# Attention and mixture of experts on one core: x2 transposes beside the shift rows, front stages moved, experts a beat later

## The chip, the cores and the metric

One NeuronCore of one Trainium2 chip runs the whole kernel. The metric is the device time of one execution, in microseconds (us): the median of three runs of the kernel before, compared with the same for the changed kernel. The profile is of one further execution.

## The reference

Eight batches of 256 rows with 128 features, all in float32:

```python
def reference(x, ctx, Wq, bq, Wk, bk, Wv, bv, Wo, bo, Wr, br, W1, b1, W2, b2):
    # x, ctx: (8, 256, 128); 16 heads of 8; 8 experts of 256
    q, k, v = heads(layernorm(x) @ Wq + bq), heads(ctx @ Wk + bk), heads(ctx @ Wv + bv)
    x = x + merge(softmax(q @ k.T / sqrt(8)) @ v) @ Wo + bo
    n = layernorm(x)
    top_p, top_i = top_k(softmax(n @ Wr + br), 2)
    cw = sum(one_hot(top_i, 8) * top_p[..., None], axis=-2)
    h = relu(einsum('bsh,ehd->bsed', n, W1) + b1)
    y = einsum('bsed,edh->bseh', h, W2) + b2
    return x + einsum('bseh,bse->bsh', y, cw)
```

## The kernel before

The work is one pipeline over eight batches, written out in **beats**. `BEATS = 4`: a new batch enters every four beats. Each of the five instruction streams (TensorE, VectorE, ScalarE, GpSimd and SyncE, which issues most DMAs) is a loop `for t in beats`, and in beat t it does, in a fixed order, the stages that are due. A constant says in which beat of a batch a stage is due: stage S of batch n in beat 4n + S (lines 32 to 35). `at`, `later` (batches 4 to 7, whose S may be negative: they are prepared while earlier batches run), `before_last` (batches 0 to 6), `early` (batches 1 to 3, prepared in beats 0 to 3) and `late` (one beat more for batches 4 to 7) pick the batch. Nothing but semaphores joins the streams: an instruction waits until what it needs is counted, and everything behind it on its engine waits too.

The stages of a batch, with their beats before the change:

- front, for batches 4 to 7: loads of context (-10) and x (-13), statistics of x on VectorE (STATS, -10), the inverse root on GpSimd and xn on ScalarE (NORM, -9), transposes of xn and context on TensorE with their copy inT (IN_T, -7), projections of q, k and v (PROJECT, -6), their copies, the split of q and k into a high and a low part (low on GpSimd, `query_key_low`), and six or seven DMAs that stack the parts in Qs and Ks (STACK, -5);
- 0 to 3, MAXIMA: TensorE makes the scores of four heads a beat for their maxima (L1389), VectorE reduces them (`maxima`, L997); in beats 1 and 3 GpSimd splits eight of them (`split_maxima`), and in beats 2 and 4 (SHIFTS) TensorE transposes them, ScalarE copies them out of the PSUM bank misc (`take_shift`) and a DMA puts them into Qs as shift rows;
- 3 to 6, SCORES: the scores again with the shift (L1383), the exponentials (`exponentials`, L797); 4 to 7, VALUES: the product with v (L1358); 7, HEADS, and 8, CONTEXT: transposes, division (`heads` on VectorE), output projection, residual and statistics (`residual`), the root, and x2n on ScalarE at the end of its beat 8 (for batch 0 after the first exponentials of beat 9, L901);
- 9, X2_T and ROUTER: `x2_transposes` on TensorE between the two runs of scores, two copies on ScalarE (`take_x2`), the low part on GpSimd (`x2_low`), the router's matmul after the second run of scores, then `top_two`, `rank` and `choose` on VectorE, `router_exp` on ScalarE and `combine_weights` on GpSimd; 10, COMBINED: the weights are transposed and copied (`store_weights`), stored to DRAM and loaded back broadcast into cw_b (`broadcast_weights`, 256 KB and 768 KB);
- 11 to 14, HIDDEN: four of sixteen hidden tiles a beat (three matmuls each, L1324), gated on VectorE (`gate`, L1010), split by ScalarE (`first_part`) and GpSimd (`second_part`, on VectorE for odd tiles after beat 31); 12 to 15, DOWN: four tiles a beat of the second product (three matmuls each, L1337); 14, BIAS2; 16, OUT. For batches 4 to 7 each of these comes one beat later (`LATE = 4`).

The scores for maxima, the hidden tiles and the v projection take turns in three PSUM banks (`turn_order`, `turn_taken`): a new user waits until VectorE or ScalarE has read what stood there three turns before. All small transposes and products share the PSUM bank misc; `take_bank` makes TensorE wait until the last users of it have been copied. The last batch's stages after its heads stand in `ending`, at fixed beats counted from ENDING = 35 and between the expert tiles; their beats don't depend on X2_T or HIDDEN.

At the start GpSimd also splits off the low parts of the expert weights (`weights_low`, beats 6 to 9, two parts a beat) from what ScalarE rounds (`weights_high`, beats 5 to 8), and in beat 7 (FOLD_BIAS) adds a bias to the x of four batches. W2 and W1 are loaded into cw_b's two halves: W2 at once, W1 in four parts in beats 4 to 7, each behind a wait for exponentials (L551 to L553). In beats 8 to 10 TensorE runs two empty matmuls (`keep_busy`).

Of the kernel before, what the change touches and what calls it, by code (L numbers as in the profile page):

```python
# [8 lines left out]
ACT = mybir.ActivationFunctionType  # L9
AX = mybir.AxisListType  # L10

B, S, D = 8, 256, 128
H, DK = 16, 8
E, DF = 8, 256
P = 128
NT = S // P
TILES = E * DF // P
# [11 lines left out]

STATS, NORM, IN_T, PROJECT, STACK, LOAD_CTX, LOAD_X, ADD_BIAS = -10, -9, -7, -6, -5, -10, -13, -6
MAXIMA, SHIFTS, SCORES, VALUES = 0, (2, 4), 3, 4
HEADS, CONTEXT, X2_T, ROUTER, COMBINED = 7, 8, 9, 9, 10
HIDDEN, DOWN, BIAS2, OUT = 11, 12, 14, 16

EARLY = 4

# [11 lines left out]
LAST = B - 1  # L50
PICK_STEPS = 2
SPLITS, SPLIT_HI_FROM, SPLIT_LO_FROM = 4, 5, 6
BIAS_SUM, FOLD_BIAS, LOAD_W1 = range(3, 7), 7, 4
BUSY_IDENT, BUSY_LOADS, BUSY_STACK, BUSY_BEATS = 6, 4, 8, 2


# [13 lines left out]
def at(t, beat):  # L70


    n, over = divmod(t - beat, BEATS)
    return Batch(n) if over == 0 and 0 <= n < B else None


def before_last(t, beat):


    b = at(t, beat)  # L80
    return b if b and b.n < B - 1 else None
# [112 lines left out]
def xattn_moe(nc, x, ctx_in, Wq, bq, Wk, bk, Wv, bv, Wo, bo, Wr, br, W1, b1, W2, b2, out):  # L194
    es = ExitStack()
    with es:
# [255 lines left out]
        def _(sp):  # L452
# [30 lines left out]
            def load_small():  # L483
                sp.dma_start(wo[:, :], Wo).then_inc(wtail_loaded, 16)
                sp.dma_start(bo_b[:, 0, :], bo.broadcast_to([P, D])).then_inc(wtail_loaded, 16)
                sp.dma_start(bv_col[:, :], bv.rearrange("o d -> d o")).then_inc(bv_loaded, 16)
                sp.dma_start(br_b[:, 0, :], br.broadcast_to([P, E])).then_inc(wtail_loaded, 16)
                sp.dma_start(wr[:, :], Wr).then_inc(wtail_loaded, 16)

            def load_down():  # L490
                sp.dma_start(w2_in, W2).then_inc(w2_loaded, 16)
# [1 line left out]
                for k in range(2):  # L493
                    sp.dma_start(b2_in[k * E:(k + 1) * E, :], b2).then_inc(w2_loaded, 16)

            def load_hidden(k):
                rows = slice(k * TILES // SPLITS, (k + 1) * TILES // SPLITS)
                sp.dma_start(w1_in[:, rows, :], W1[:, rows, :]).then_inc(w1_loaded, 16)

            def stack(b):  # L500


                if b.n >= QK_BUFS:
                    sp.wait_ge(s_ready, H // 2 * (b.n - QK_BUFS + 1))
                    sp.wait_ge(zero_rows_ready, 1)
                    sp.dma_start(Qs[b.buf][3::4, :, :].bitcast(F32), zero_rows[:, :, :]).then_inc(stacked[b.buf], 16)
                else:
                    sp.wait_ge(q_rows_ready, b.n + 1)
                    sp.wait_ge(k_rows_ready, b.n + 1)
                sp.wait_ge(qk_hi_ready, 2 * b.n)  # L510
                stack_whole(Qs, q_hi, (0, 1), b.buf, b.par)
                stack_whole(Ks, k_hi, (0, 2), b.buf, b.par)
                sp.wait_ge(qk_lo_ready, 2 * b.n)
                stack_whole(Qs, q_lo, (2,), b.buf, b.par)
                stack_whole(Ks, k_lo, (1,), b.buf, b.par)
# [27 lines left out]
            load_down()  # L543
            stack(Batch(1))
            stack(Batch(2))
            for t in beats:
                if t == SCORES + 2:

                    sp.wait_ge(p_ready, HG + 1)
                    stack(Batch(EARLY - 1))  # L550
                if 0 <= t - LOAD_W1 < SPLITS:  # L551
                    sp.wait_ge(p_ready, QUAD * (t - SCORES))
                    load_hidden(t - LOAD_W1)  # L553
                b = late(t, OUT)
                if b:
                    sp.wait_ge(out_ready, b.n + 2)
                    sp.dma_start(out[:, b.rows(), :], x_all[:, b.rows(), :]).then_inc(stored, 16)
                b = later(t, LOAD_CTX)
                if b:

                    sp.wait_ge(inT_ps, b.n - 1)
                    load_context(b, c_loaded)
                b = later(t, STACK)
                if b:
                    stack(b)
                for half in range(2):
                    b = at(t, SHIFTS[half])
                    if b and b.n >= FIRST_SHIFTS:
                        shift(b, half)
                b = at(t, COMBINED)  # L570
                if b:
                    broadcast_weights(b)
                b = later(t, LOAD_X)
                if b:
                    if b.n > EARLY:
                        sp.wait_ge(stat_ready[0], b.n)
                    load_x(b, x_loaded)
            sp.wait_ge(stored, 16 * B)

# [182 lines left out]
        def _(act):  # L762
# [11 lines left out]

            def take_shift(b, half):
                act.wait_ge(shift_ps[half], b.n + 1)
                act.activation(shift_rows[:, half, :], misc[0:2 * HG, half * S:half * S + S], ACT.Copy).then_inc(shift_ready[half], 1)
                if b.n < FIRST_SHIFTS:
                    g = group_of(b, half)
                    act.wait_ge(shift_ready[half], b.n + 1)  # L780
                    act.dma_start(Qs[b.buf][64 * g + 3:64 * g + 64:16, :, :].bitcast(F32),
                                  shift_rows[:, half, :].bitcast(F32)).then_inc(shifts_in[half], 16)
# [394 lines left out]
        def _(pe):  # L1177
# [10 lines left out]
            def take_bank(*uses):  # L1188
                for before, of in last_use:
                    pe.wait_ge(*taken[before](of))  # L1190
                last_use[:] = uses

            def transpose(dst, src):
                return pe.transpose(dst, src, ident[0:src.shape[0], 0:src.shape[0]])  # L1194

            def shift_transposes(b, half):
                pe.wait_ge(parts_ready[half], b.n + 1)
                for t in range(NT):
                    last = transpose(misc[0:2 * HG, half * S + t * P:half * S + (t + 1) * P],
                                     negm_parts[:, half, t, :, :, :].rearrange("p b a q -> p (b a q)").bitcast(F32))  # L1200
                last.then_inc(shift_ps[half], 1)

# [62 lines left out]
                last.then_inc(v_ps, 1)  # L1265

            def x2_transposes(b):
                take_bank(("x2T", b))
                pe.wait_ge(x2n_ready, NT * b.n + NT)
                for t in range(NT):  # L1270
                    last = transpose(misc[:, t * P:(t + 1) * P], x2n[:, t, :])
                last.then_inc(x2T_ps, 1)
# [196 lines left out]
            for t in beats:  # L1469
# [4 lines left out]
                if v:  # L1474
                    values(v, vq)
                uses = [(name, of) for name, of in (("ctxT", before_last(t, CONTEXT)), ("shift1", at(t, SHIFTS[1])),
                                                    ("cwT", before_last(t, COMBINED)), ("shift0", at(t, SHIFTS[0]))) if of]
                if uses:
                    take_bank(*uses)
                b = at(t, SHIFTS[1])  # L1480
# [2 lines left out]
                b = before_last(t, CONTEXT)  # L1483
                if b:
                    context_transposes(b)
                b = at(t, SHIFTS[0])
                if b:
                    shift_transposes(b, 0)
# [3 lines left out]
                b = late(t, OUT)  # L1492
                if b and t <= ENDING:
                    out_transposes(b)
                b = before_last(t, X2_T)
                if b:
                    x2_transposes(b)
                b = early(t, 1)
                if b:
                    query_key(b)  # L1500
# [86 lines left out]
```

## Time and profile before

| | us |
|---|---|
| median of 3 runs (264.34 to 266.52) | 264.89 |
| the profiled execution | 266.29 |
| its span, first to last instruction | 264.5 |
| TensorE / VectorE / ScalarE / GpSimd busy | 233.3 / 191.0 / 181.8 / 158.9 |
| mean granted TensorE clock | 0.973 |

The profiled execution is 1.4 us longer than the median of the other runs, and lies within their spread; 1.8 us of it lie outside its span. Matmuls overlap in the records, so TensorE's busy time is more than its work. "negm<-turn_bank" names an instruction by what it writes and reads, L997 by its line, and "<-" behind a wait names what ended it. A beat is found in the timeline by the first matmul of L1383 or L1389 of a new group; beat 0 begins at 13.53 us, beat 34 at 217.78.

### The profile page before, as it was taken

To read this page: it belongs to the slowest core of one execution; us is meant where nothing else is said; L and a number is where in the kernel's file an instruction comes from. 1 tells how busy PE (TensorE), PEld (TensorE's weight loads), DVE (VectorE), ACT (ScalarE), POOL (GpSimd) and SP (SyncE) were. 2 spreads that over 40 slices of the span, in tenths; PEclk is the share of its full clock that TensorE was granted. 3 is DMA by queue.
4 is the path that set the end of the run, shared out by engine and by line. 5 is a ranking of instruction groups with operands and counts; after the bars stand their busy time and mean duration, and the time that the engine had idled before them with its cause. 6 is when DMAs were issued, how large, how long until landed. Compare 5 with 4: busy or idle time off the path is not lost.

```text
span 264.5 us, 6241 instructions
## 1 busy us (share of the span) xinstructions
PE 233.3 (88%) x2188; PEld 181.6 (69%) x2188; DVE 191.0 (72%) x482; ACT 181.8 (69%) x453; POOL 158.9 (60%) x335
## 2 busy tenths in 40 slices
PE   6785886959889999999999999998999999988994
PEld 6663453536567777777777777776767767987993
DVE  7577567654687778777877687888787576786993
ACT  4377366775887879777967797685877687474651
POOL 6677505497367866776667666751776455365351
PEclk9999799895999999999999999999999999999999
DMA  5467117000350043113410441032005002000200
GB/s 176 139 203 228 49 48 227 11 5 20 129 195 5 20 180 128 45 21 133 158 38 1 93 175 62 0 87 103 0 5 160 6 21 74 11 0 25 79 22 20
DMA packets 15679, 20.49 MB, mean 77 GB/s; under 512 B 2640, under 2 KB 12832, under 8 KB 15520
## 3 DMA queue, kind: packets, MB, share of 16 engines
q1 hardware_dynamic: 14704, 19.63, 23.1%
q10 hardware_dynamic: 944, 0.46, 0.6%
q8 instruction: 18, 0.29, 0.5%
q14 instruction: 13, 0.11, 0.1%
HBM read 11.89 MB, written 1.11 MB: 49 GB/s over the span
## 4 chain that ended last, share of the span: by engine, by line
PE 51%; ACT 21%; DVE 12%; issue 6%; POOL 5%; DMA 4%; ACTq 1%; POOLq 0%
PE turn_bank L1324 11%; PE y_bank L1337 9%; PE s_bank L1383 8%; ACT probs L797 7%; PE o_bank L1358 6%; PE misc L1194 5%; DVE negm L997 4%; ACT g_hi L773 4%; DMA Qs<-shift_rows 3%; DVE g_t L1010 3%; ACT x2n L767 3%; PE y_bank L1309 2%; PE o_bank L1337 2%; PE turn_bank L1389 1%; DVE stats L987 1%
## 5 line engine op out<-in xcount | busy, mean ns | idle before, releaser
L997 DVE TENSOR_REDUCE negm<-turn_bank 128x2 f32<-128x512 f32 x128 | 82.5, 687 | 43.6 <-PE turn_bank L1389 43.3
L678 POOL TENSOR_TENSOR g_lo<-g_t,g_hi 128x256 fp32r<-128x256 f32 x104 | 74.5, 745 | 24.4 <-ACT g_hi L773 24.3
L797 ACT ACTIVATE probs<-s_bank 128x512 f32<-128x512 f32 x128 | 68.8, 589 | 12.5 <-PE s_bank L1383 11.2
L773 ACT ACTIVATE g_hi<-g_t 128x256 fp32r<-128x256 f32 x128 | 51.2, 416 | 34.5 <-DVE g_t L1010 33.8
L1010 DVE SCALAR_TENSOR_TENSOR g_t<-turn_bank,b_neg,cw_b 128x256 f32<-128x256 f32 x128 | 56.2, 477 | 9.8 <-PE turn_bank L1324 9.0
L1383 PE MATMUL s_bank<-Qs,Ks 32*128 32x256 f32 x256 | 35.0, 337 | 12.0 <-ACT probs L797 6.3
L1324 PE MATMUL turn_bank<-x2T_hi,w_hi 128*128 128x256 f32 x128 | 41.2, 322 | 4.1 <-DVE g_t L1010 3.6
L1383 PEld LDWEIGHTS s_bank<-Qs,Ks 32*128 32x128 f32 x256 | 21.1, 190 | 27.4 <-ACT probs L797 14.7
L1358 PE MATMUL o_bank<-probs,v_pad 128*32 128x256 f32 x512 | 36.3, 403 | 0.0
L1324 PE MATMUL turn_bank<-x2T_lo,w_hi 128*128 128x256 f32 x128 | 35.8, 279 | 0.0
L1324 PE MATMUL turn_bank<-x2T_hi,w_lo 128*128 128x256 f32 x128 | 35.8, 279 | 0.0
L1389 PE MATMUL turn_bank<-Ks,Qs 32*128 32x256 f32 x256 | 33.5, 325 | 1.2 <-DMA Qs<-q_hi 0.7
L1337 PE MATMUL y_bank<-g_hi,w_lo 128*128 128x256 f32 x112 | 31.8, 284 | 0.7 <-DVE g_lo L1072 0.7
L1337 PE MATMUL y_bank<-g_lo,w_hi 128*128 128x256 f32 x112 | 31.4, 280 | 0.0
L1337 PE MATMUL y_bank<-g_hi,w_hi 128*128 128x256 f32 x112 | 31.4, 280 | 0.0
L1324 PEld LDWEIGHTS turn_bank<-x2T_hi,w_hi 128*128 128x128 f32 x128 | 24.1, 188 | 9.5 <-DVE g_t L1010 6.0
L1324 PEld LDWEIGHTS turn_bank<-x2T_lo,w_hi 128*128 128x128 f32 x128 | 24.2, 189 | 0.0
L1324 PEld LDWEIGHTS turn_bank<-x2T_hi,w_lo 128*128 128x128 f32 x128 | 24.1, 188 | 0.0
L639 POOL CAST negm_parts<-negm 128x16 fp32r<-128x16 f32 x16 | 3.7, 231 | 31.8 <-DVE negm L997 31.8
L1389 PEld LDWEIGHTS turn_bank<-Ks,Qs 32*128 32x128 f32 x256 | 21.2, 190 | 2.2 <-DVE negm L997 1.0
L1337 PEld LDWEIGHTS y_bank<-g_hi,w_lo 128*128 128x128 f32 x112 | 21.0, 188 | 1.2 <-DVE g_lo L1072 0.9
L1358 PEld LDWEIGHTS o_bank<-probs,v_pad 128*32 128x32 f32 x512 | 13.8, 113 | 10.7 <-issue 1.6
(171 smaller groups left out, 420.0 us busy)
## 6 DMA issues: line engine op xcount, KB each, us to landing
cw_b<-cw_scratch SPq DMA_DIRECT2D x6, 768.0 KB, 5.7
cw_b<-cw_scratch SPq DMA_DIRECT2D x10, 256.0 KB, 3.9
Ks<-k_hi SPq DMA_DIRECT2D x16, 128.0 KB, 2.1
Qs<-q_hi SPq DMA_DIRECT2D x14, 128.0 KB, 2.2
x_all<-in_x_dram SPq DMA_DIRECT2D x8, 128.0 KB, 3.2
Ks<-k_lo SPq DMA_DIRECT2D x8, 128.0 KB, 2.1
Qs<-q_lo SPq DMA_DIRECT2D x8, 128.0 KB, 2.1
cw_b<-in_L_ffn_W_dram SPq DMA_DIRECT2D x1, 1024.0 KB
```

Of the source, the lines that this page charges most:

```text
L678: pool.tensor_tensor(g_lo[:, n % G_BUFS, :], g_t[:, n % G_BUFS, :], g_hi[:, n % G_BUFS, :].bitcast(F32), ALU.subtract).then_inc(g_lo_ready ...
L767: act.activation(dst[:, t, :], x_all[:, NT * b.n + t:NT * b.n + t + 1, :], ACT.Identity, bias=nmr[:, ln, t:t + 1], scale=rstd[:, ln, t:t + ...
L773: act.activation(g_hi[:, n % G_BUFS, :], g_t[:, n % G_BUFS, :], ACT.Copy).then_inc(g_hi_ready, 1)
L797: act.activation(probs[:, h % P_BUFS, :, :], s_bank[h % 2][:, :, :], ACT.Exp, scale=EXP_SCALE).then_inc(p_ready, 1)
L997: dve.tensor_reduce(negm[:, b.par, :, maxima_head(b, h)], scores_bank(b, h), AX.X, ALU.max, negate=True).then_inc(negm_ready, 1)
L1010: dve.scalar_tensor_tensor(g_t[:, n % G_BUFS, :], hidden_bank(b, n), b1_neg[:, n:n + 1], cw_b[:, b.par, e, :], op0=ALU.max, op1=ALU.mult)\
L1194: return pe.transpose(dst, src, ident[0:src.shape[0], 0:src.shape[0]])
L1324: last = pe.matmul(hidden_bank(b, n), w[:, n, :], xT[:, b.par, :], start=k == 0, stop=k == 2)
L1337: last = pe.matmul(y_of(b), w[:, n, :], g[:, n % G_BUFS, :], start=n == 0 and k == 0, stop=n == TILES - 1 and k == 2)
L1358: last = pe.matmul(o_bank[cols, g, :], padded[:, head // 2, 16 * j:16 * j + 32], probs[:, n % P_BUFS, k, :], start=j == 0 and k == 0, stop ...
L1383: last_s = pe.matmul(s_bank[j][:, t, :], Ks[s.buf][rows, quad, t * P:(t + 1) * P], Qs[s.buf][rows, quad, :], start=True, stop=True)
L1389: last_m = pe.matmul(scores_bank(m, k + j)[:, t, :], Qs[m.buf][rows, quad, t * P:(t + 1) * P], Ks[m.buf][rows, quad, :], start=True, stop= ...
```

## The change

Front stages (batches 4 to 7): statistics, root, and input transposes come 2, 2 and 3 beats earlier, projection and stacking 2, the context's load 3. The load of x keeps its beat, is now one beat ahead of its use, and for batch 4 moves into the first loads. The x2 transposes and the router come one beat later and now share their beat with the first half's shift rows: that half moves to the other half of misc, x2T is added to the uses that `take_bank` takes together, and `x2_transposes` follows the context's transposes in the stream. COMBINED, HIDDEN, DOWN, BIAS2 and OUT are one beat later, so the experts of batches 0 to 3 come one beat behind their old place (for batches 4 to 7 the extra beat of `late` stays, so they stand two behind the plain count); LAST_BEAT grows by one. ENDING stays. W1 is loaded in four transfers at once after batch 2's stack, without the waits.

```diff
--- before.py
+++ after.py
@@ -29,10 +29,10 @@
 
 
 
-STATS, NORM, IN_T, PROJECT, STACK, LOAD_CTX, LOAD_X, ADD_BIAS = -10, -9, -7, -6, -5, -10, -13, -6
+STATS, NORM, IN_T, PROJECT, STACK, LOAD_CTX, LOAD_X, ADD_BIAS = -12, -11, -10, -8, -7, -13, -13, -6
 MAXIMA, SHIFTS, SCORES, VALUES = 0, (2, 4), 3, 4
-HEADS, CONTEXT, X2_T, ROUTER, COMBINED = 7, 8, 9, 9, 10
-HIDDEN, DOWN, BIAS2, OUT = 11, 12, 14, 16
+HEADS, CONTEXT, X2_T, ROUTER, COMBINED = 7, 8, 10, 10, 11
+HIDDEN, DOWN, BIAS2, OUT = 12, 13, 15, 17
 
 EARLY = 4
 
@@ -50,7 +50,7 @@
 LAST = B - 1
 PICK_STEPS = 2
 SPLITS, SPLIT_HI_FROM, SPLIT_LO_FROM = 4, 5, 6
-BIAS_SUM, FOLD_BIAS, LOAD_W1 = range(3, 7), 7, 4
+BIAS_SUM, FOLD_BIAS = range(3, 7), 7
 BUSY_IDENT, BUSY_LOADS, BUSY_STACK, BUSY_BEATS = 6, 4, 8, 2
 
 
@@ -486,6 +486,7 @@
                 sp.dma_start(bv_col[:, :], bv.rearrange("o d -> d o")).then_inc(bv_loaded, 16)
                 sp.dma_start(br_b[:, 0, :], br.broadcast_to([P, E])).then_inc(wtail_loaded, 16)
                 sp.dma_start(wr[:, :], Wr).then_inc(wtail_loaded, 16)
+                load_x(Batch(EARLY), x_loaded)
 
             def load_down():
                 sp.dma_start(w2_in, W2).then_inc(w2_loaded, 16)
@@ -493,9 +494,10 @@
                 for k in range(2):
                     sp.dma_start(b2_in[k * E:(k + 1) * E, :], b2).then_inc(w2_loaded, 16)
 
-            def load_hidden(k):
-                rows = slice(k * TILES // SPLITS, (k + 1) * TILES // SPLITS)
-                sp.dma_start(w1_in[:, rows, :], W1[:, rows, :]).then_inc(w1_loaded, 16)
+            def load_hidden():
+                for k in range(SPLITS):
+                    rows = slice(k * TILES // SPLITS, (k + 1) * TILES // SPLITS)
+                    sp.dma_start(w1_in[:, rows, :], W1[:, rows, :]).then_inc(w1_loaded, 16)
 
             def stack(b):
 
@@ -543,14 +545,12 @@
             load_down()
             stack(Batch(1))
             stack(Batch(2))
+            load_hidden()
             for t in beats:
                 if t == SCORES + 2:
 
                     sp.wait_ge(p_ready, HG + 1)
                     stack(Batch(EARLY - 1))
-                if 0 <= t - LOAD_W1 < SPLITS:
-                    sp.wait_ge(p_ready, QUAD * (t - SCORES))
-                    load_hidden(t - LOAD_W1)
                 b = late(t, OUT)
                 if b:
                     sp.wait_ge(out_ready, b.n + 2)
@@ -571,9 +571,8 @@
                 if b:
                     broadcast_weights(b)
                 b = later(t, LOAD_X)
-                if b:
-                    if b.n > EARLY:
-                        sp.wait_ge(stat_ready[0], b.n)
+                if b and b.n > EARLY:
+                    sp.wait_ge(stat_ready[0], b.n)
                     load_x(b, x_loaded)
             sp.wait_ge(stored, 16 * B)
 
@@ -774,7 +773,7 @@
 
             def take_shift(b, half):
                 act.wait_ge(shift_ps[half], b.n + 1)
-                act.activation(shift_rows[:, half, :], misc[0:2 * HG, half * S:half * S + S], ACT.Copy).then_inc(shift_ready[half], 1)
+                act.activation(shift_rows[:, half, :], misc[0:2 * HG, S:2 * S], ACT.Copy).then_inc(shift_ready[half], 1)
                 if b.n < FIRST_SHIFTS:
                     g = group_of(b, half)
                     act.wait_ge(shift_ready[half], b.n + 1)
@@ -1196,7 +1195,7 @@
             def shift_transposes(b, half):
                 pe.wait_ge(parts_ready[half], b.n + 1)
                 for t in range(NT):
-                    last = transpose(misc[0:2 * HG, half * S + t * P:half * S + (t + 1) * P],
+                    last = transpose(misc[0:2 * HG, S + t * P:S + (t + 1) * P],
                                      negm_parts[:, half, t, :, :, :].rearrange("p b a q -> p (b a q)").bitcast(F32))
                 last.then_inc(shift_ps[half], 1)
 
@@ -1265,7 +1264,8 @@
                 last.then_inc(v_ps, 1)
 
             def x2_transposes(b):
-                take_bank(("x2T", b))
+                if b.n == LAST:
+                    take_bank(("x2T", b))
                 pe.wait_ge(x2n_ready, NT * b.n + NT)
                 for t in range(NT):
                     last = transpose(misc[:, t * P:(t + 1) * P], x2n[:, t, :])
@@ -1474,7 +1474,8 @@
                 if v:
                     values(v, vq)
                 uses = [(name, of) for name, of in (("ctxT", before_last(t, CONTEXT)), ("shift1", at(t, SHIFTS[1])),
-                                                    ("cwT", before_last(t, COMBINED)), ("shift0", at(t, SHIFTS[0]))) if of]
+                                                    ("cwT", before_last(t, COMBINED)), ("shift0", at(t, SHIFTS[0])),
+                                                    ("x2T", before_last(t, X2_T))) if of]
                 if uses:
                     take_bank(*uses)
                 b = at(t, SHIFTS[1])
@@ -1483,6 +1484,9 @@
                 b = before_last(t, CONTEXT)
                 if b:
                     context_transposes(b)
+                b = before_last(t, X2_T)
+                if b:
+                    x2_transposes(b)
                 b = at(t, SHIFTS[0])
                 if b:
                     shift_transposes(b, 0)
@@ -1492,9 +1496,6 @@
                 b = late(t, OUT)
                 if b and t <= ENDING:
                     out_transposes(b)
-                b = before_last(t, X2_T)
-                if b:
-                    x2_transposes(b)
                 b = early(t, 1)
                 if b:
                     query_key(b)
```

## Rows read from the trace of the kernel before

**Rows 1.** The page, part 1: busy us (share of the span) and instructions per engine.

```profile
PE 233.3 (88%) x2188; PEld 181.6 (69%) x2188; DVE 191.0 (72%) x482; ACT 181.8 (69%) x453; POOL 158.9 (60%) x335
```

**Rows 2.** Stretches: length, busy us (instructions) of each engine, granted clock, DMA share, GB/s.

```profile
53.89:61.82 7.93, 5.68 (x47) 4.22 (x47) 4.45 (x19) 4.98 (x14) 6.63 (x12) 0.82 0.01 2
61.82:68.37 6.55, 6.20 (x50) 3.70 (x49) 3.23 (x8) 3.85 (x9) 4.84 (x11) 0.70 0.10 24
74.17:80.90 6.73, 6.26 (x66) 4.77 (x65) 5.77 (x16) 4.87 (x13) 4.35 (x9) 1.00 0.44 139
155.73:179.44 23.71, 22.58 (x240) 17.41 (x239) 18.65 (x47) 17.81 (x45) 16.40 (x33) 1.00 0.27 80
179.44:204.74 25.30, 23.02 (x239) 17.56 (x238) 20.40 (x51) 18.39 (x47) 14.45 (x30) 1.00 0.19 55
204.74:223.00 18.26, 17.39 (x166) 13.47 (x165) 11.55 (x35) 14.04 (x37) 9.29 (x20) 1.00 0.05 13
228.75:244.82 16.07, 14.32 (x112) 13.21 (x111) 12.31 (x40) 9.21 (x28) 8.99 (x19) 1.00 0.04 11
248.64:251.79 3.15, 3.15 (x29) 3.04 (x27) 2.87 (x7) 2.20 (x6) 1.91 (x3) 1.00 0.00 0
```

**Rows 3.** The view of waits: who waited <- for whom: us in total, times, longest.

```profile
DVE negm L997 <- PE turn_bank L1389: 43.3, 54, 3.0
```

**Rows 4.** The same view, the four beats 16 to 19.

```profile
101.42:108.07 6.65, 6.47 (x67) 4.98 (x66) 6.08 (x16) 4.78 (x13) 4.37 (x9) 1.00 0.50 161
108.07:115.82 7.75, 6.94 (x67) 5.48 (x66) 5.65 (x20) 5.91 (x18) 5.78 (x14) 1.00 0.01 2
115.82:122.79 6.97, 6.97 (x71) 5.64 (x71) 4.97 (x12) 5.22 (x13) 5.87 (x10) 1.00 0.14 35
122.79:128.56 5.77, 5.59 (x61) 4.37 (x60) 4.33 (x8) 5.51 (x14) 3.13 (x9) 1.00 0.49 193
```

**Rows 5.** The chain that ended last, in order of time: start us, us, what.

```profile
40.99 3.60 DMA Qs<-shift_rows
...
108.67 0.86 ACT x2n L767 x2
109.53 0.97 ACT probs L797 x2
...
111.36 1.29 DVE negm L997 x2
...
113.95 0.49 DVE g_t L1010
...
115.46 0.44 PE misc L1194 x4
...
121.55 0.86 PE misc L1251 x4
122.42 0.44 PE turn_bank L1263 x4
```

**Rows 6.** Timeline, 50 to 64 us: GpSimd, then ScalarE and TensorE (start us, us, operation).

```profile
50.13 2.78 POOL L673 TENSOR_TENSOR x_all<-x_all,bo_b 128x256 f32<-128x256 f32 x4 [0.61 <-DVE bo_b L1164]
...
56.70 2.49 POOL L624 TENSOR_TENSOR w_lo<-cw_b,w_hi 128x512 fp32r<-128x512 f32 x2
...
61.44 0.73 POOL L649 TENSOR_TENSOR rsum_e<-psum_e,minus_one 128x2 f32<-128x2 f32 x1 [0.63 <-ACT pexp L828]
...
63.46 0.22 POOL L664 TENSOR_TENSOR cw<-cw,cw_hi 128x16 f32<-128x16 f32 x1
...
56.78 0.88 ACT L767 ACTIVATE x2n<-x_all,nmr,rstd 128x128 f32<-128x128 f32 x2 [1.02 <-POOL nmr L605]
...
57.80 0.41 PE L1194 MATMUL misc<-ident,x2n 128*128 128x128 f32 x2 [2.17 <-ACT x2n L767]
```

**Rows 7.** DMA issues: KB each, median us from issue to landing.

```profile
x_all<-in_x_dram SPq DMA_DIRECT2D x8, 128.0 KB, 3.2
...
Qs<-zero_rows SPq DMA_DIRECT2D x4, 128.0 KB, 6.0
```

## Prediction

> **What bounds the kernel now.** I read the page's busy shares first [rows 1]: no engine is idle for long, and TensorE at 88% looks like the bound. It is not quite one. Its matmuls overlap in the records (29 of them fit into 3.15 us of a stretch without a gap, 0.11 us apiece [rows 2], while each is shown with more), so a busy share near 90% still holds gaps. The view of waits says where they are [rows 3]: VectorE waits 43.3 us for the scores of the maxima that TensorE makes, and TensorE makes those beside the scores that follow on ScalarE's exponentials. The engines wait for each other in a ring, inside every beat.
>
> Next I read beats. A beat begins where the first matmul of L1383 or L1389 of a new group starts; by that the beats 16, 17, 18 and 19 take 6.65, 7.75, 6.97 and 5.77 us, together 27.14 us for one batch [rows 4], and the groups of four before and after them agree closely. I call a beat by its place in the group of four: A (16, 20, ...), B, C and D. The chain in order of time shows what sets each [rows 5]. In B: x2n ends late in ScalarE's queue (108.67 + 0.86), so the first exponentials start 1.4 us into the beat; the second maxima end at 112.65, the router's work on VectorE fills 112.65 to 113.95 (1.30 us), the first gate frees a bank, and TensorE ends with the transposes of the next inputs (0.44). In C the chain is TensorE itself, up to the projections at 121.55 (0.86 + 0.44 = 1.30 us). In A and D it changes hands. B has the most waiting: matmuls run in 6.94 of its 7.75 us, in C in all of 6.97. Over the batch they run in 25.98 of 27.14 us, and the records show them long; I put TensorE's own work at 25, an estimate, so that no reordering can win more than about 2 us a batch.
>
> At the front there is one special place. GpSimd works 2.78 us on four bias sums from 50.13 on, 2.5 us on two parts of weights (w_lo), 1.35 us on the root, and only then gives batch 0's nmr, just before 56.78; x2n follows for 0.88, and TensorE stands 2.17 us until 57.80 for the x2 transposes [rows 6]. Beat 9 (53.89 to 61.82) takes 7.93 us with no expert in it, and right after the stall the granted clock is 0.70 over beat 10, so part of it ran at 1.2 in place of 2.4 GHz [rows 2].
>
> **The change part by part, against the profiled execution** (266.29 us for a span of 264.5; the median of the three runs is 264.89, so I take the difference over to that).
>
> *The x2 transposes one beat later.* At beat 9 TensorE no longer waits 2.17 us, nor for the copies and the router behind them. ScalarE does still wait: x2n of batch 0 stands ahead of the second exponentials in beat 9, and the change leaves it there. x2n ends at 57.7, a pair of exponentials takes 1.0 [rows 5], and beat 10 could start at 58.7 in place of 61.82: 3.1 us early. What is late next is GpSimd. Its queue then holds w_lo to 59.2, batch 5's root (1.4, moved here from beat 11), the split of the maxima (0.5), the q and k low parts of batch 4 (two of the size of a bias sum, 2.78/4 each, so 1.4, moved from beat 11) and two more w_lo (2.5): to 65.0, and behind that x2_low (0.7) and the combining, which takes 2.24 us from 61.44 to 63.68 [rows 6], so the weights of batch 0 are there at 68. By my walk through the queues beat 10 lasts 6.5 to 7 (the shift transposes wait for the split, ScalarE's xn of batch 5 waits for the root), beat 11 starts at about 65 to 66, its second scores wait for the weights until 68.4, and beat 12 starts at 70.5 where it started at 74.17. Beat 12 has no down matmuls now, and ends at about 77.3 where it ended at 80.90. Front: -3.5, from both sides 0 (GpSimd takes all of it) to -5 (no wait in beats 10 and 11).
>
> *W1 in one go.* Four loads of 256 KB issue at about 24.6 instead of in beats 4 to 7. Nothing waits for W1 before beat 7 and no engine waits there now. It clears the shift rows' transfer of beat 6, which took 3.60 us [rows 5] behind W1 and the stack of batch 3. But ScalarE's xn of batch 4 moves from beat 7 into beat 5 and pushes that shift's issue back by 0.9. I take -0.4 (it is in the -3.5), ends 0 and -1.8 (half of the 3.60). The extra load of x ahead of W2 costs SyncE one issue of 0.5 us in front of waits that it meets anyway: nothing.
>
> *Front stages moved: the four beats anew.* A gets the projection (+1.30 on TensorE) and first statistics (VectorE, behind the gates, hidden by TensorE's projection); it loses ScalarE's xn at its start, which had held the first exponentials for 0.6, of which 0.4 counts: 6.65 + 1.30 - 0.4 = 7.5. B loses the router's 1.30, the 0.44 for inputs and 0.3 of x2n's delay, since x2n now runs beside the projection: 7.75 - 2.0 = 5.75. C loses the projection (-1.30) but gets the router (+1.30 on VectorE), its matmuls and the wait for the copies (+0.5) and the input transposes (+0.5): 7.95; in it ScalarE comes 1 us late from B (q and k conversions and an xn of 0.86 at B's end), and I count this as inside the beat's waits. D gets the weight transposes and batch 0 to 3's bias matmuls: 6.3. Sum 27.5 against 27.14. Each number is good to 0.4, so a period costs between -1.0 and +1.5. TensorE's own work bounds it below at 25.
> Counted: beats 13 to 15 take 20.0 in place of 20.5 (-0.5); 16 to 19 +0.4; 20 to 23 lack the xn and input transposes of an eighth batch, -1.2 (the front ends two beats sooner); together -0.8 for 16 to 23. Beats 24 to 31 have no front in either kernel: 23.71 + 25.30 now [rows 2]. There x2n is no longer covered by a projection and holds the exponentials of B for 2 us; by the same walk 50 us: +0.9. Beats 32 to 34 (18.26 us now) lose the wait for x2T in 33 and get the router in 34: -0.7.
>
> *Experts a beat later.* One more beat of experts alone stands at the end. Such a beat takes 3.15 us between 248.64 and 251.79, where nothing else disturbs it, and 16.07/4 = 4.0 us between 228.75 and 244.82, where the last batch's own stages cut in [rows 2]. These stages keep their beats, and the added beat falls behind them: 3.2, ends 2.8 and 4.0.
>
> *A load that changes its place.* The x of batches 6 and 7 is now issued right behind a 768 KB broadcast, and used one beat later rather than three. Loads of x land 3.2 us after issue; the zero rows, which today stand in just that place, land after 6.0 [rows 7]. With 6.0 the x of batch 6 lands about when VectorE has done beat 12's gates, and batch 7's 1 us before: I take 0, by the loads' own 3.2, with ends 0 and +2 (1 us at each of the two). The zero rows' 6.0 us bear out a rule of the Trainium skill, DMA: Bandwidth & Descriptors, section "Queues, rings and completion order": an engine consumes the descriptors of a ring in their order, and SyncE has one row of rings. By the rule the 6.0 holds for these two loads; with half a microsecond of wait for the first of them the sum would be 264.0 and not 263.5.
>
> Sum: -3.5 - 0.5 - 0.8 + 0.9 - 0.7 + 3.2 = -1.4 us; 264.89 - 1.4 = 263.5 us.
>
> **Rivals.** *Fast.* The beats fit better than I walked them: the router's chain in C runs beside TensorE's work, and the wait for the copies is covered. For it: TensorE's work is only 25 of 27.14, and in C ScalarE and VectorE are busy for less than in B (5.22 and 4.97 against 5.91 and 5.65 us [rows 4]). Against it: VectorE's 1.30 stands before the gates wherever it is put. A C beat of 7.45 in place of 7.95, six times (14, 18, ... 34), gives 263.5 - 3.0 = 260.5 us.
> *Slow: C becomes the long beat.* One mechanism: in C the shift copy, two x2T copies and the second exponentials stand in a row on ScalarE, the first exponentials come late behind xn, and the router's chain starts only then; the 1 us that I counted as covered is on the path, in each of the six C beats with a router (14 to 34). +1.0 x 6 = 6.0, less 1.1, as the beats 22, 26 and 34 have no q and k conversions ahead of them and lose 0.37 less each: 263.5 + 4.9 = 268.4 us. It decides from 0.7 us per C beat on. For it: today's B, with the same chain and no projection, is the longest beat of the four. Against it: only three of the six have an xn ahead.
> *No gain at the front.* The transposes no longer wait, but ScalarE and GpSimd hold beats 10 and 11 so that beat 13 starts less than 1 us earlier than today's; the end still costs 3.2. 263.5 + 2.7 = 266.2 us. For it: rows 6, GpSimd is the late one there and gets 2.8 us more work before the combining.
>
> **How the numbers follow.** A measurement of this kernel can tell about 1%, 2.65 us, from no change. My forecast, 263.5 (its own range 261.5 to 265.5), gets 0.37: 0.29 within 1%, 0.06 faster, 0.02 slower. Fast gets 0.30 (0.29 faster, 0.01 same); slow 0.19 (0.16 slower, 0.03 same); no gain at the front 0.14 (0.12 same, 0.02 slower). Faster 0.35, same 0.45, slower 0.20. For the range I take 258.8, a fast case with a period at 26 and the front's -5, to 268.5, the slow case.
>
> **What would show it.** Beat 10 starting near 58.7 and beat 12 near 70.5 show the front right; GpSimd's last combining step near 68 shows the cause. Periods from beat 13 on between 27.1 and 27.8, with a B beat under 6 and a C beat near 8, show the regrouping right; a C beat of 9 is the slow rival, one of 7.4 the fast one. No wait of VectorE's statistics for x shows the load harmless. From the end of the last exponentials to the end of the span it must be 3 us longer. The forecast is wrong if the groups of four leave 26.6 to 28, or if beat 13 doesn't start between 76 and 79.

## The result, and the profile after

The changed kernel takes 267.04 us (median of 20 runs, 265.22 to 269.89), the kernel before 265.6 us in the runs beside it. The ratio is 1.006 (95% 1.0034 to 1.0086): slower by 1.4 us in the medians, where 1.4 us faster was forecast. Ratios, here and below, are of the fast runs alone (17 of these 20). The profiled execution took 268.1 us for a span of 266.3.

Page of the changed kernel, part 1 (as [rows 1]):

```profile
PE 235.7 (88%) x2192; PEld 183.9 (69%) x2192; DVE 192.7 (72%) x484; ACT 180.3 (68%) x453; POOL 156.5 (59%) x333
```

The shares tell nothing, as before. The stretches do; the columns are those of [rows 2] and [rows 4]: beats 9 to 12, beats 16 to 19, beats 24 to 27 together, 28, 29, 30, and from 32 to the last batch's first hidden tile.

```profile
53.20:57.14 3.94, 3.11 (x37) 2.00 (x36) 2.51 (x4) 3.36 (x8) 3.78 (x7) 1.00 0.00 0
57.14:64.37 7.23, 5.37 (x49) 3.62 (x49) 4.03 (x13) 5.32 (x17) 6.59 (x12) 0.84 0.33 111
64.37:69.59 5.22, 5.22 (x44) 2.91 (x44) 2.94 (x7) 4.00 (x10) 2.61 (x8) 0.57 0.12 30
69.59:76.85 7.26, 6.07 (x62) 4.56 (x61) 6.54 (x19) 4.55 (x11) 2.47 (x8) 1.00 0.48 183
96.03:103.64 7.61, 7.27 (x73) 5.97 (x72) 6.54 (x19) 5.15 (x14) 3.88 (x9) 1.00 0.43 142
103.64:109.55 5.91, 5.91 (x59) 4.63 (x58) 4.51 (x9) 4.84 (x14) 3.64 (x10) 1.00 0.18 47
109.55:117.07 7.52, 6.76 (x70) 5.19 (x70) 5.63 (x20) 6.04 (x20) 6.15 (x13) 1.00 0.32 107
117.07:122.95 5.88, 5.88 (x65) 4.65 (x64) 4.33 (x8) 5.04 (x13) 5.40 (x10) 1.00 0.06 20
149.01:174.48 25.47, 23.90 (x251) 18.81 (x250) 20.41 (x51) 18.57 (x48) 15.83 (x33) 1.00 0.14 49
174.48:179.32 4.84, 4.51 (x53) 3.30 (x52) 4.19 (x11) 2.92 (x7) 1.48 (x3) 1.00 0.73 216
179.32:186.70 7.38, 5.65 (x47) 3.90 (x47) 4.41 (x10) 4.23 (x10) 2.47 (x8) 0.88 0.06 20
186.70:196.57 9.87, 9.56 (x64) 7.17 (x64) 5.93 (x20) 5.30 (x16) 5.24 (x12) 0.57 0.00 2
202.42:221.32 18.90, 17.48 (x164) 13.73 (x163) 11.15 (x35) 13.48 (x35) 7.79 (x17) 1.00 0.18 59
```

Beat 9 shrank from 7.93 to 3.94 us, beat 10 starts at 57.14, beat 13 at 76.85 (80.90 before). A period is 26.92 us, with 7.61, 5.91, 7.52 and 5.88 for 7.5, 5.75, 7.95 and 6.3 by the walk. What stands out is beat 30: the matmuls of an ordinary beat (64) take 9.87 us at a granted clock of 0.57, so most of it ran at 1.2 and not at 2.4 GHz. Before it lie two thin beats. `LATE = 4` makes the experts of batch 4 pause for a beat; the pause now falls on 28 (no hidden tiles) and 29 (no down tiles). The chain that ended last, from the last maxima of beat 28 on, shows what 29 waits for:

```profile
177.65 0.68 DVE negm L996
178.33 0.34 DVE x_all L1058
...
178.69 0.50 DVE stats L986 x2
...
179.96 0.71 POOL rstd L601
...
181.37 0.48 ACT x2n L766
181.85 0.97 ACT probs L796 x2
182.82 0.04 issue
182.86 0.39 PE s_bank L1383 x2
...
191.45 0.99 PE misc L1280 x4
192.44 0.84 PE turn_bank L1324 x3
193.28 0.64 PE y_bank L1337 x3
...
195.94 0.35 PE turn_bank L1324 x3
```

Residual, statistics, root, x2n and exponentials stand in a row, and TensorE's second scores wait for them until 182.86. In beat 30 the chain is TensorE alone, three matmuls taking 0.64 us where they take 0.35 at its end, once the full clock is back. ScalarE and TensorE in the timeline of the changed kernel have the two waits:

```profile
180.97 0.88 ACT L766 ACTIVATE x2n<-x_all,nmr,rstd 128x128 f32<-128x128 f32 x2 [1.16 <-POOL nmr L604]
182.86 0.39 PE L1383 MATMUL s_bank<-Qs,Ks 32*128 32x256 f32 x2 [1.43 <-ACT probs L796]
```

The small predictions can be read too. GpSimd's last combining step ends at 66.82 (forecast 68), and the x of batch 6, issued at 71.00 and landed 5.2 us later, is read by VectorE at 76.24, as it comes free of the gates; no wait is shown. The timeline and the DMA issues from 70 to 76 us:

```profile
66.60 0.22 POOL L663 TENSOR_TENSOR cw<-cw,cw_hi 128x16 f32<-128x16 f32 x1
...
71.00 0.43 SPq L455 DMA_DIRECT2D x_all<-in_x_dram  x1
...
74.48 1.65 DVE L1009 SCALAR_TENSOR_TENSOR g_t<-turn_bank,b_neg,cw_b 128x256 f32<-128x256 f32 x4
76.24 0.49 DVE L986 BATCH_NORM_STATS2 stats<-x_all 128x6 f32<-128x128 f32 x2
```

```profile
cw_b<-cw_scratch SPq DMA_DIRECT2D x1, 768.0 KB, 5.4
...
x_all<-in_x_dram SPq DMA_DIRECT2D x1, 128.0 KB, 5.2
```

That load took 5.2 us and not the 3.2 of its kind, and the x of batch 7, issued at 95.04 in the same place, 5.5. The Trainium skill, DMA: Bandwidth & Descriptors, section "Queues, rings and completion order", says that each engine consumes the descriptors of a ring in ring order, so the load comes behind the broadcast; the trace agrees, and the zero rows, which gave up that place, land after 2.5 us (3.5 for this one) in place of 6.0.

### The profile page after: what moved, and what is told of

It reads as the page before. It is cut to its first block, busy times and chain, and to the rows that moved or that the text cites. A ratio compares the mean times of both kernels' runs of the same rounds, so it can differ in the third digit from the quotient of the medians.

```text
span 266.3 us, 6250 instructions
## 1 busy us (share of the span) xinstructions
PE 235.7 (88%) x2192; PEld 183.9 (69%) x2192; DVE 192.7 (72%) x484; ACT 180.3 (68%) x453; POOL 156.5 (59%) x333
## 4 chain that ended last, share of the span: by engine, by line
PE 60%; ACT 18%; POOL 8%; DVE 6%; issue 5%; DMA 2%; ACTq 1%; POOLq 0%
PE turn_bank L1324 15%; PE y_bank L1337 12%; PE o_bank L1358 8%; PE s_bank L1383 7%; PE misc L1193 5%; ACT probs L796 5%; PE y_bank L1309 2%; ACT g_hi L772 2%; DVE negm L996 2%; PE misc L1280 2%; POOL w_lo L623 2%; PE o_bank L1337 2%; ACT shift_rows L776 1%; ACT x2n L766 1%; PE turn_bank L1389 1%
## 5 line engine op out<-in xcount | busy, mean ns | idle before, releaser
L677 POOL TENSOR_TENSOR g_lo<-g_t,g_hi 128x256 fp32r<-128x256 f32 x102 | 72.6, 736 | 23.4 <-ACT g_hi L772 23.1
L1009 DVE SCALAR_TENSOR_TENSOR g_t<-turn_bank,b_neg,cw_b 128x256 f32<-128x256 f32 x128 | 57.0, 478 | 12.2 <-PE turn_bank L1324 11.5
L1324 PEld LDWEIGHTS turn_bank<-x2T_hi,w_hi 128*128 128x128 f32 x128 | 24.7, 193 | 5.0 <-DVE g_t L1009 1.6
L1324 PEld LDWEIGHTS turn_bank<-x2T_lo,w_hi 128*128 128x128 f32 x128 | 24.8, 194 | 0.0
L1337 PEld LDWEIGHTS y_bank<-g_hi,w_hi 128*128 128x128 f32 x112 | 21.4, 191 | 0.0
L1337 PEld LDWEIGHTS y_bank<-g_lo,w_hi 128*128 128x128 f32 x112 | 21.3, 190 | 0.0
```

Of the source, the lines that this page charges most:

```text
L677: pool.tensor_tensor(g_lo[:, n % G_BUFS, :], g_t[:, n % G_BUFS, :], g_hi[:, n % G_BUFS, :].bitcast(F32), ALU.subtract).then_inc(g_lo_ready ...
L1009: dve.scalar_tensor_tensor(g_t[:, n % G_BUFS, :], hidden_bank(b, n), b1_neg[:, n:n + 1], cw_b[:, b.par, e, :], op0=ALU.max, op1=ALU.mult)\
L1324: last = pe.matmul(hidden_bank(b, n), w[:, n, :], xT[:, b.par, :], start=k == 0, stop=k == 2)
L1337: last = pe.matmul(y_of(b), w[:, n, :], g[:, n % G_BUFS, :], start=n == 0 and k == 0, stop=n == TILES - 1 and k == 2)
```

## The experiments

The theory after the comparison: the steps of the walk hold, and the loss is the granted clock, which the pause of the experts lets fall. The rival: the pause itself, or the waits of the C beats and the end, cost the time, and the clock only shows it. 1 us is 0.38% of the kernel before; all ratios are to it.

**No extra beat for the late batches** (`e1_no_late`), and **only for the last** (`e2_late7`):

```diff
-LATE = 4
+LATE = B        # e1;  LATE = 7 in e2
```

> The changed kernel without the extra beat of batches 4 to 7 (LATE = B): hidden tiles run without a gap from beat 12 to beat 43, and the experts of batches 4 to 7 stand in the beats where they stood in the kernel before. Clock theory (after the two thin beats 28 and 29 the clock falls and beat 30 takes 9.9 us in place of 6.7): both the fall (3.2 us) and the beat at the end (3.5 us) go, so 5 to 6.5 us below the changed kernel, about 1.5% below the kernel before, beat 30 near 7.0, and the clock 1.00 over it. End theory (only the added beat at the end costs; the fall of the clock is chance and strikes both kernels alike): 3 to 3.5 us below the changed kernel, about 0.7% below the kernel before.

> The changed kernel with the extra beat given to batch 7 alone (LATE = 7): as many beats as in the changed kernel, but the hidden tiles pause in beat 40 in place of 28. Clock theory: beats 28 to 30 take 7.6, 5.9 and 6.6 and the clock stays full there; the total work is the same, so 2 to 3 us below the changed kernel, 0.3 to 0.5% below the kernel before. End theory: within 0.7 us of the changed kernel.

Measured: e1 263.92 us, ratio 0.995 (0.9915 to 0.9986); e2 264.46 us, 0.9975 (0.9945 to 1.0005). Without the pause the beats 28 to 30 of e1 are full and stay at the full clock, but its front shows a fall of its own (beats 11, 12, 28, 29, 30):

```profile
65.08:70.94 5.86, 5.86 (x44) 3.38 (x44) 3.02 (x7) 3.93 (x10) 3.04 (x10) 0.50 0.10 27
70.94:79.89 8.95, 7.84 (x61) 5.32 (x60) 6.59 (x19) 4.61 (x11) 2.05 (x6) 0.79 0.45 148
177.55:183.86 6.31, 5.97 (x66) 4.76 (x65) 5.66 (x15) 3.85 (x10) 2.57 (x7) 1.00 0.45 162
183.86:190.49 6.63, 5.99 (x60) 4.64 (x60) 4.76 (x10) 5.01 (x12) 4.18 (x9) 1.00 0.06 20
190.49:197.09 6.60, 6.00 (x66) 4.74 (x65) 5.38 (x20) 4.67 (x15) 4.05 (x9) 1.00 0.02 6
```

So the change without the beat of `LATE` is faster than the kernel before, by 0.5%. No run takes that beat out of the kernel before, so how much the same edit would give there is not shown. From beat 34 on e1 takes 48.0 us where the changed kernel takes 51.1: the extra beat costs 3.1 there, and saves only 0.7 by leaving work out of beats 28 to 30 at the full clock (19.54 against 4.84 + 7.38 + 6.60 = 18.82). By its size e1 came out as the end theory said, 2.9 us below the changed kernel and not 5 to 6.5. e2 has as many beats as the changed kernel and is 2.3 us below it, where the end theory allowed 0.7; but in its trace the time from beat 34 on is 49.2 us, 1.9 less than in the changed kernel, so its pause is also cheaper at the end. Neither run separates the clock from the pause.

**The pause filled** with empty matmuls (`e3_busy_gap`, 16 and 8 of them), and with few (`f3_busy_small`, 3):

```diff
+                if t == 29:
+                    pe.wait_ge(out_ready, LATE + 1)
+                    keep_busy(y_bank[:, S:S + P], 3)     # 16 in e3, and 8 more behind the scores
                 if m or s:
                     scores(1, m, mq, s, sq)
```

> The changed kernel with 24 empty matmuls in beat 29, 16 of them where TensorE waits for the exponentials (1.4 us) and 8 after the second scores. Clock theory: if they keep the clock up, beat 30 falls from 9.9 to about 6.7 and the time by 2 to 3 us; if the clock falls all the same, the time is that of the changed kernel within 0.5 us. End theory: the changed kernel's time, up to 0.5 us more, whatever the clock does.

> The changed kernel with 3 empty matmuls (0.24 us each, by the trace of the 24) in the wait of beat 29, in place of 24 that took 5 us. Clock theory: the matmuls fit into the wait; if they keep the clock up the time is 1 us below the changed kernel's, about 0.2% above the kernel before. If so few don't keep it up, or the fall is chance: the changed kernel's, 0.6% above the kernel before.

Measured: e3 269.66 us, 1.0146 (1.0104 to 1.0188); f3 265.33 us, 1.0043 (1.0009 to 1.0078). In e3 the filler is far too long: the 16 matmuls take 3.84 us (0.24 each, shown as two records each), and beat 29 10.94. Yet beat 30 is at 6.60 us. The timeline of e3, and the stretches 28, 29 and 30 of f3:

```profile
183.35 3.84 PE L1309 MATMUL y_bank<-ident 128*128 128x128 f32 x32 [0.52 <-DVE x_all L1065]
```

```profile
174.94:179.79 4.85, 4.51 (x53) 3.30 (x52) 4.20 (x11) 2.92 (x7) 1.49 (x3) 1.00 0.59 205
179.79:186.80 7.01, 5.93 (x54) 4.10 (x54) 4.49 (x11) 4.24 (x10) 2.10 (x7) 1.00 0.05 19
186.80:193.40 6.60, 6.00 (x66) 4.73 (x66) 5.39 (x20) 4.94 (x16) 4.47 (x10) 1.00 0.01 2
```

Three matmuls, for which a stand of 1.43 us had room, keep the clock at 1.00, with the same experts and the same chain of x2n. So in the traces the clock is a cause of its own. Its worth in the times is less than the 3.3 us of the profile pair: f3 is at 1.0043 where the changed kernel is at 1.006: 0.5 us where 1 was expected, and the intervals overlap.

**W1 in four loads in beats 4 to 7 again** (`e4_w1_old`: the old loop for W1 put back into the changed kernel):

```diff
-            load_hidden()
             for t in beats:
+                if 0 <= t - LOAD_W1 < SPLITS:
+                    sp.wait_ge(p_ready, QUAD * (t - SCORES))
+                    load_hidden(t - LOAD_W1)
```

> The changed kernel with the loads of W1 back in beats 4 to 7 behind their waits. My prediction counted 0.4 us for this part: the shift rows of beat 6 are sent among W1's parts again, beat 7 starts up to 1.5 us later, and beat 12 0.4 to 1.5 us later, since GpSimd's weights are late by as much. Rival: GpSimd and the clock at the front hide it, and beat 12 and the time stay within 0.3 us.

Measured: 268.06 us, 1.0097 (1.0062 to 1.0132) against 1.006: the early W1 is worth 1.0 us in the medians and ratios, with overlapping intervals, where 0.4 was forecast. Beat 6 takes 6.05 us in e4 and 4.87 in the changed kernel, beat 7 3.38 and 4.02. Against the kernel before the gain is not seen. There beat 6 took 5.91 us in the profiled execution, whose W1 parts were issued at 40.92, just ahead of the shift rows at 40.99; in its three further traces (f1, g3, g4) the shift rows go first, and beat 6 takes 4.3 to 4.6. Beats 5 to 8 together take 17.7 us in these three, 19.0 in the profiled one, 19.2 in e4, and 18.5 in all nine traces with the early W1.

**Both kernels once more, unchanged** (`f1_before_again`, `f2_after_again`), for what differs from one execution to the next:

> The kernel before, unchanged, for a second trace. My sum set a forecast for every stretch against one profiled execution. If that one was typical, beat 13 begins near 80.9 again and beats 16 to 34 repeat within 0.05 us a beat. Rival: its front was slower than usual (clock 0.82 and 0.70 over beats 9 and 10), beat 13 begins 1 to 2 us earlier here, and the front's gain of 4 us, read from one pair of traces, is 1 to 2 us too large.

> The changed kernel, unchanged, for a second trace. Clock theory: beats 28 and 29 repeat (4.85 and 7.4), beat 30 takes between 6.6 and 9.9, by how far the clock falls in it, on average 1 us above 6.6 (that is what the first four experiments leave for it), never below 6.6. End theory: as f1, no more than the noise of a beat.

Measured: 265.94 and 266.16 us, one execution each. From beat 13 on, the beats away from the falls repeat within 0.1 us. Where the clock falls they don't: beat 30 takes 7.62 us at 0.85 in f2 (9.87 at 0.57 in the first profile), and is 8.55 at 0.74 in e4. In the kernel before, beats 9 and 10 have 0.50 and 0.67 in f1 where [rows 2] has 0.82 and 0.70, and take the same time, 7.85 and 6.55 us:

```profile
53.47:61.32 7.85, 7.69 (x46) 5.27 (x47) 4.40 (x19) 4.92 (x14) 5.58 (x11) 0.50 0.00 0
61.32:67.87 6.55, 6.30 (x50) 3.71 (x49) 3.24 (x9) 3.75 (x9) 4.85 (x11) 0.67 0.08 24
```

This doesn't make the clock free in beat 9. In [rows 6] TensorE stood 2.17 us for x2n; in f1 it runs at half the clock up to the x2 transposes and stands 0.16 us there (0.37 in g3). Two different limits give nearly the same length:

```profile
56.72 0.66 PE L1194 MATMUL misc<-ident,x2n 128*128 128x128 f32 x2 [0.16 <-ACT x2n L767]
```

**The front filled**, in e1 (`f4_busy_front`), in the changed kernel (`g2_after_busy_front`), there together with the three matmuls of beat 29 (`g1_after_busy_both`), and in the kernel before where [rows 6] has the stand of 2.17 us (`g4_before_busy_front`: four of them in beat 9, ahead of `x2_transposes`):

```diff
+                if t in (10, 11):
+                    pe.wait_ge(bo_ready, 1)
+                    keep_busy(y_bank[:, S:S + P], 4 if t == 10 else 2)
                 if m or s:
                     scores(1, m, mq, s, sq)
```

> e1_no_late with 4 empty matmuls in beat 10 where TensorE waits for the exponentials, and 2 in beat 11 where it waits for the weights. If the half clock over beats 10 to 12 (0.84 and 0.57 in the changed kernel's trace, beat 12 even 8.95 in place of 7.26 in e1's) costs time, 1 to 1.5 us below e1_no_late, 0.9 to 1.1% below the kernel before. If GpSimd and ScalarE set these beats whatever the clock, e1_no_late's time within 0.5 us.

> The changed kernel with the empty matmuls in beats 10 and 11 alone. Theory: 1 us faster than the changed kernel, ratio 1.002, beats 10 to 12 at a clock near 1.00 in the profile and beat 13 starting at 76.7; beat 30 still takes 7.5 us or more. Rival (the half clock at the front is no loss, as GpSimd's late weights set beat 12 anyway): ratio stays at 1.006.

> The changed kernel with empty matmuls at both places where its clock fell: four in beat 10 and two in beat 11 ahead of the second scores, and three in beat 29. Theory (the clock falls are most of what the forecast missed): the front's fall is worth about 1 us (the same edit gave 0.3 to 0.4% to the kernel with LATE = B) and the one at beat 30 about 0.5 to 1, so the ratio to the kernel before is 0.998 (0.995 to 1.001), the 1.4 us under it that the walk gave less what beats 32 to 34 cost. Rival (the clock is a small part, and the added expert beat and beats 32 to 34 make the change slower): 1.003 or more.

> The kernel before with four empty matmuls in beat 9, in the 2.17 us in which TensorE stands for x2n. The matmuls take about 1 us of that wait, so they hold nothing up. If the half clock of beat 10 in the kernel before is bought by that stand, its granted clock over beat 10 rises from 0.70 to over 0.9 and the kernel is 0.5 to 1 us faster: ratio 0.997. Then the front's gain of the change would be partly one that the kernel before could have had without it. Rival: the clock falls by what TensorE did before the stand, not in it, and the ratio is 1.000.

| | us | ratio (95%) |
|---|---|---|
| changed kernel | 267.04 | 1.006 (1.0034 to 1.0086) |
| g2: front filled | 265.71 | 1.0024 (0.9992 to 1.0057) |
| g1: front and pause filled | 264.92 | 0.9985 (0.9955 to 1.0016) |
| e1: no extra beat | 263.92 | 0.995 (0.9915 to 0.9986) |
| f4: no extra beat, front filled | 262.88 | 0.9918 (0.989 to 0.9946) |
| g4: kernel before, filled | 265.92 | 1.0002 (0.9961 to 1.0043) |

Stretches of g1, beats 10, 11, 12, 29 and 30:

```profile
58.31:65.52 7.21, 5.45 (x56) 3.68 (x56) 3.91 (x16) 5.91 (x18) 6.96 (x13) 1.00 0.34 114
65.52:69.96 4.44, 3.85 (x47) 2.58 (x48) 2.40 (x4) 3.39 (x8) 2.23 (x8) 1.00 0.12 31
69.96:77.23 7.27, 6.08 (x61) 4.57 (x61) 6.64 (x20) 4.56 (x11) 2.47 (x8) 1.00 0.55 183
...
179.69:186.70 7.01, 5.93 (x53) 4.10 (x53) 4.49 (x11) 4.23 (x10) 2.10 (x7) 1.00 0.06 19
186.70:193.31 6.61, 6.01 (x65) 4.74 (x66) 5.40 (x20) 4.95 (x16) 4.48 (x10) 1.00 0.01 2
```

The filler adds only empty matmuls in stands of TensorE, and g1 is 0.75% under the changed kernel: 2.0 us, half at each place; its interval lies wholly under that of the changed kernel. The single steps of 1 us (0.8 from e1 to f4) are each near what the intervals allow. In g2's trace beat 11 still fell to 0.73 and beat 13 started at 78.97, where 76.7 was expected, so the filler is not safe.

g4's times show no gain, but it tests little. In its trace x2n ends at 56.02, just as TensorE comes free, and the filler, at half the clock, holds the x2 transposes until 57.19:

```profile
55.86 1.50 PE L1309 MATMUL y_bank<-ident 128*128 128x128 f32 x8
```

Even so beat 10 is at the full clock there, and beats 9 to 11 take 19.5 us for 20.3. Whether the half clock costs the kernel before anything stays open; g4's interval allows 1 us either way.

**Experts later, alone**, in the kernel before (`g3_before_hidden_later`):

```diff
-HIDDEN, DOWN, BIAS2, OUT = 11, 12, 14, 16
+HIDDEN, DOWN, BIAS2, OUT = 12, 13, 15, 17
```

> The kernel before with its hidden tiles, down tiles, second bias and output one beat later and nothing else (the gate that hidden tiles pass is at beat 12 of a batch). Theory: the beat added at the end costs 3.5 us, the beats 11 and 12 without experts or without down give 1 back, and the pause that LATE = 4 makes now falls on beats 28 and 29, the second of which waits for x2n and the x2 transposes: its thin pair of beats lets the clock fall once more for about 1 us in the mean. Together +3.5, ratio 1.013 (1.009 to 1.017). Rival (the pause is harmless where the front stages stay at their places): 1.009 or less. If the end is hidden beside the last batch's own stages, 1.003 or less.

Measured: 270.08 us (6 runs), 1.0147 (1.0084 to 1.021), against an expected 1.013; the interval just reaches the rival's 1.009. Beats 28 to 30 of g3:

```profile
178.29:183.14 4.85, 4.51 (x53) 3.30 (x52) 4.20 (x11) 2.92 (x7) 1.49 (x3) 1.00 0.01 3
183.14:191.56 8.42, 6.24 (x53) 4.30 (x52) 5.56 (x21) 5.31 (x16) 3.81 (x12) 0.91 0.05 18
191.56:199.29 7.73, 7.73 (x62) 5.30 (x62) 4.63 (x9) 4.75 (x12) 4.38 (x9) 0.66 0.02 5
```

The fall moves with the pause and needs no stage of the front to be moved: beat 28 at 4.85 us again, then 0.91 and 0.66. The rest of the change, regrouping, front and W1, takes the kernel from 1.0147 to 1.006, a gain of 2.3 us, with intervals that just overlap.

## Why the prediction was wrong

Its terms, against the pair of profiles, and against a mean over the traces that share the stretch: beat 13 starts at 77.96 in six traces of kernels with the changed front and no filler (76.85 to 79.89), at 80.66 in two of the kernel before; beats 24 to 31 take 51.82 us in four with the pause and no filler in it (53.41, 50.91, 50.89, 52.07), 49.01 in both of the kernel before.

| us | forecast | profiles | mean |
|---|---|---|---|
| front, to beat 13 | -3.5 | -4.05 | -2.7 |
| beats 13 to 15 | -0.5 | -1.34 | -1.3 |
| beats 16 to 23 | -0.8 | -1.33 | -1.3 |
| beats 24 to 31 | +0.9 | +4.40 | +2.8 |
| beats 32 to 34 | -0.7 | +0.64 | +0.6 |
| beat added at the end | +3.2 | +3.48 | +3.5 |
| sum | -1.4 | +1.8 | +1.6 |

**The step that failed** is "Beats 24 to 31 have no front in either kernel ...: +0.9". The walk for its beats was good: f3, with the clock held, takes 49.76 us, +0.75. What it left out is that the pause, by moving one beat, comes to lie before x2n's chain. Before, the pause lay on 27 and 28, with 4.20 and 6.50 us, and the clock stayed at 1.00. I priced the stages and not what two thin beats in a row do to the clock of the third. In the traces the fall costs 1.1 to 3.7 us of this stretch, in the times 0.5 to 1.0.

**Beats 32 to 34** have the wrong sign. Beat 33 gave back 0.85 as forecast, but beat 34 went from 5.2 to 6.1 us, with batch 6's router in it, and beat 32 from 6.3 to 6.9. Into beat 32, with the experts two beats behind, fall the bias matmuls of batch 4, 0.43 us that the sum left out:

```profile
205.84 0.38 PE L1517 MATMUL y_bank<-cwT_parts,bias_hi 16*128 16x256 f32 x1
206.06 0.28 PE L1518 MATMUL y_bank<-cwT_parts,bias_lo 8*128 8x256 f32 x1
```

Beat 32 takes 6.9 us in all eight traces of that order, g3 among them, and 6.3 in the six others; beat 34 takes 6.1 in all ten traces with the router there. No run changed either alone, so the causes are read from traces, not shown.

**The front** was right in its places: beat 10 at 57.1 (58.7 said), beat 12 at 69.6 (70.5), beat 13 inside 76 to 79. GpSimd's late weights were there 1.2 us sooner. But at the front too the clock falls, in every trace without a filler there (beat 11 at 0.50 to 0.57, beat 12 twice at 0.79): with it held, beat 13 starts at 76.7 (f4) or 77.2 (g1), else at 78.0 in the mean. The forecast kept beat 10 at "6.5 to 7" and never asked where the half clock of [rows 2] would go. It did not vanish with the stall: it moved to beat 11, which takes 5.2 to 5.9 us so and 4.4 with the clock held, and in the times it costs 1 us.

Part of the front's gain is not that of the x2 transposes. From beat 9 to beat 13 the kernel before takes 27.0 us, g3 with only the experts later 25.4, the changed kernel 24.3 in the mean of the six traces: on these traces 1.6 of the 2.7 us come with the experts alone. And the forecast rested on two readings that of the four traces of the old front only its own has: the stand of 2.17 us ahead of the x2 transposes (0.16 in f1, 0.37 in g3), and the transfer of 3.60 us in beat 6.

**The four beats anew** and the **load of x** held: A, B and C within 0.45 us of their values, D at 5.88 for 6.3, the period at 26.9 against 27.5, which erred to the good side. The added beat was 0.3 dearer than 3.2. The 0 for the load of x held as a wait, though the load took the longer of the two durations; it had no slack left. **W1** was priced by that transfer: the old loads, put back into the changed kernel (e4), cost about 1.0 for 0.4, but with everything that the change moves there, beats 5 to 8 are 0.8 slower than in three of the four traces of the old front; which move costs this was not tested.

**The rivals.** None was what happened. *No gain at the front* named nearly the size that the ratio shows, 266.2, for a wrong reason: the front gained. C never became the long beat (7.52), so *Slow* falls, and *Fast* was right about C and about the periods, and lost it to the clock and to beats 32 to 34.

With both falls filled (g1) the kernel is at -0.4 us and not at -1.4. The rest is of the size of the miss in beats 32 to 34, but lies within g1's interval. The clock fell at beat 30 in all four traces with the pause unfilled; how far it falls from one execution to the next stays open, and the 20 times of the changed kernel spread over 4.7 us.

## What to carry to other kernels

When a stage is moved, look for the thinnest stretch that the new order makes on TensorE, and ask what the clock will do right behind it: a short beat looks like a gain and can be paid for in the next. A pause in one kind of work should not be laid beside a chain that TensorE waits for; and where a constant buys such a pause with a beat at the end, try the order without it first (here 3 us). Two to four empty matmuls in a stand that is there anyway test whether the clock is the cause; take a second trace first, to see that the stand is there in other executions too.

## What the runs showed of the hardware that was not expected

TensorE need not stand long to lose its clock: in beats 28 and 29 matmuls ran for 10.2 of 12.2 us, its longest stand was 1.43 us, and the clock was 0.88 over beat 29 and 0.57 over beat 30. The Trainium skill, TensorE: Matmul & The Clock Gate, section "A second HAM failure mode: psum-queue depth-cycling", tells of a kernel whose engine stood often and briefly between groups of matmuls and whose clock swung for it. These traces agree in that no long stand was needed; that kernel's pattern was not run here.

The fall varies between executions of one program: beat 30 took 9.87 and 7.62 us, with a granted clock of 0.57 and 0.85. An empty fp32 matmul of 128 columns takes 0.24 us at the full clock, so 16 of them cost 3.84. And an equal length doesn't show that a clock is free: beat 9 of the kernel before takes 7.93 us at 0.82 with a stand of 2.17 us in it, and 7.85 at 0.50 with one of 0.16.
